# Two-layer image tower on one core: the last block of the first mixture added by one-hot products, nested conditional blocks, value tiles inside the first attention's loop, embedding by chunks

### What is the reference?

```python
h = tok(x, W)                                   # 576 tokens x 256, from 768 features
h = h + attention0(layernorm(h))                # 16 images x 36 tokens, 16 heads, causal
h = h + mixture0(layernorm(h))                  # 8 experts, 2 of them for each token, and a shared one
h = h + x0_plus_attention1(layernorm(h))        # with a second layernorm inside, and its own residual
h = h + mixture1(layernorm(h))                  # 9 experts, 2 of them for each token
# mixture: top 2 of sigmoid(x @ gate.T + bias), weights normalised over the two,
# sum over the chosen experts e of weight_e * expert_e(x)
```

### Which lines change?

The last block of the first mixture is no longer added by an indirect DMA. VectorE builds five one-hot tiles from the token numbers of the block, TensorE multiplies them with the block's result into five PSUM tiles, and the next layernorm adds these to the rows read back, which now hold all blocks but the last. The conditional blocks are nested, with an `Else` that runs the last one. The 46 fillers become 8. In the first attention the value tiles of a pair are made two pairs ahead inside the loop, and the scores have one PSUM buffer rather than two. The embedding finishes chunk by chunk for all tiles rather than tile by tile for the last three chunks; ten fillers stand behind it, and the query and key products of the first half wait for all five transposed tiles. The first two layernorms' normalisation now trails by five tiles in all cases.

```diff
-LAG = (4, 5, 5, None, 5)
-EARLY = (5, 9)
+LAG = 5
+SCORE_DEPTH = (1, 2)
+LAST_ON_CHIP = (True, False)
...
-            for b in range(ALWAYS - 1, BLOCKS[L]):
-                if b < BLOCKS[L] - 1:
-                    with eng.If_cmp(used, b + 1, 'IS_GT'):
-                        step(b, b % 2, b)
-                with eng.If_eq(used, b + 1):
+            def rest(b):
+                if b == BLOCKS[L] - 1:
+                    step(b, b % 2, b)
+                    return
+                with eng.If_cmp(used, b + 1, 'IS_GT'):
+                    step(b, b % 2, b)
+                    rest(b + 1)
+                with eng.Else():
                     step(b, b % 2, BLOCKS[L] - 1)
+            rest(ALWAYS - 1)
...
+                def last(b):
+                    if not LAST_ON_CHIP[L]:
+                        add(b)
+                    g.wait_ge(s_add[L], 16 * (b if LAST_ON_CHIP[L] else b + 1))
+                    if L == 0:
+                        g.sem_inc(s_added, 1)
...
-                for i in range(0 if L else IMGS):
...
+                    for p in range(2):
+                        values_in(2 * p)
+                        values_in(2 * p + 1)
+                        scores(p)
...
                     if i < PAIRS - 2:
                         scores(i + 2)
+                        if L == 0:
+                            values_in(2 * i + 4)
+                            values_in(2 * i + 5)
...
                     if not more:
                         pe.wait_ge(s_xtev[L], min(b + 2, BLOCKS[L]))
+                        if LAST_ON_CHIP[L]:
+                            add_last(b, par)
+
+                def add_last(b, par):
+                    pe.wait_ge(s_hot, 2)
+                    pe.wait_ge(s_yev[L], b + 1)
+                    for t in range(NT):
+                        n = ROWS[t]
+                        mm(PS[0:n, t, 0:D], hot[:, t, 0:n], ys[par], start=True, stop=True).then_inc(s_last, 1)
...
-            for k in range(3):
+            for k in range(6):
                 pe.wait_ge(in_patch[k], 32)
                 for t in range(NT):
-                    embed(k, t)
...
+            keep_busy(10, 6)
+            transposes_ln(0, xln, fill=2, bank=6)
             attention(0, 0)
...
             experts(0)
-            keep_busy(46, 3)
-            transposes_ln(3, xln2, fill=2)
+            keep_busy(8, 6)
+            transposes_ln(3, xln2, fill=1, bank=6)
             attention(1, 3)
...
+                    if LAST_ON_CHIP[L] and k == BLOCKS[L] - 1:
+                        v.wait_ge(s_hot, 1)
+                        for t in range(NT):
+                            last = TS(hot[:, t, :], const("iota"), float(P * (t + 1)), token[:, b:b + 1], ALU.add,
+                                      ALU.is_equal)
+                        last.then_inc(s_hot, 1)
                     v.wait_ge(s_down[L], b + 1)
...
             def summed(t):
+                n = ROWS[t]
                 v.wait_ge(s_back[t], 16)
+                v.wait_ge(s_last, t + 1)
+                return TT(h[0:n, t, :], PS[0:n, t, 0:D], h[0:n, t, :], ALU.add)
```

More of the change, by code:

```diff
@@ L132, in tower @@
         vraw = [dims(R1[0:108, 2432 + 1024 * i:2432 + 1024 * (i + 1)], 4, HEADS, DH) for i in range(2)]
-        ctxT = dims(R1[:, 2304:2304 + 2 * TOK], 2, TOK)
+        ctxT = [xnT, dims(R1[:, 2304:2304 + 2 * TOK], 2, TOK)]
         prob = [x_t[:, 576 * i:576 * (i + 1)] for i in range(2)]
@@ L156, in tower @@
         xbT = [dims(R2[:, 512 + 256 * i:512 + 256 * (i + 1)], 2, P) for i in range(2)]
+        hot = dims(R1[:, 3584:3584 + NT * P], NT, P)
+        token = rt[:, 400:400 + max(BLOCKS)]
         braw = R1[:, 0:96]
@@ L178, in tower @@
         V_BANK = (4, 5, 7)
+        V0_BANK = (2, 3)
         ctx_ps = dims(PS[:, 6, 0:HEADS * VW], HEADS, VW)
@@ L186, in tower @@
         s_clear, s_zero = sem("s_clear"), sem("s_zero")
-        s_braw, s_bsplit, s_bdram, s_bplace, s_sel = (sem(n) for n in ("s_braw", "s_bsplit", "s_bdram", "s_bplace", "s_sel"))
+        s_braw, s_bsplit, s_bdram, s_sel = (sem(n) for n in ("s_braw", "s_bsplit", "s_bdram", "s_sel"))
         s_dve = sem("dve_chain")
-        s_embed, s_h0 = sem("s_embed"), sem("s_h0")
+        s_embed = sem("s_embed")
         s_ve = [None if k == 3 else sem(f"s_ve_{k}") for k in range(5)]
@@ L199, in tower @@
         s_pt, s_ptev, s_pv, s_norm = sem2("s_pt"), sem2("s_ptev"), sem2("s_pv"), sem2("s_norm")
-        s_ct, s_ctev, s_proj, s_res, s_hb = sem2("s_ct"), sem2("s_ctev"), sem2("s_proj"), sem2("s_res"), sem2("s_hb")
+        s_ct, s_ctev, s_proj, s_hb = sem2("s_ct"), sem2("s_ctev"), sem2("s_proj"), sem2("s_hb")
         s_logit, s_z, s_sig, s_mask, s_rank, s_onehot, s_found, s_index, s_slots = (
@@ L211, in tower @@
         s_pad, s_ones = sem("s_pad"), sem("s_ones")
+        s_hot, s_last = sem("s_hot"), sem("s_last")
         def block_steps(L, eng, first, step):
@@ L403, in move_blocks, with rest @@
                                              max_val=BLOCKS[L]))
[L404 to L410, removed]
-                        add(b)
[L412 to L419, removed]
+                for b in range(ALWAYS - 2):
+                    gather(b + 3)
+                    add(b)
+                def rest(b):
+                    if b == BLOCKS[L] - 1:
+                        last(b)
+                        return
+                    with g.If_cmp(used, b + 1, 'IS_GT'):
+                        if b + 3 < BLOCKS[L]:
+                            with g.If_cmp(used, b + 2, 'IS_GT'):
+                                gather(b + 3)
+                        add(b)
+                        rest(b + 1)
+                    with g.Else():
+                        last(b)
+                def last(b):
+                    if not LAST_ON_CHIP[L]:
+                        add(b)
+                    g.wait_ge(s_add[L], 16 * (b if LAST_ON_CHIP[L] else b + 1))
+                    if L == 0:
+                        g.sem_inc(s_added, 1)
+                with g.If_cmp(used, ALWAYS, 'IS_GT'):
+                    gather(ALWAYS + 1)
+                add(ALWAYS - 2)
+                rest(ALWAYS - 1)
             g.wait_ge(s_clear, 3)
@@ L437, in _ @@
             move_blocks(0)
-            g.sem_inc(s_added, 1)
             power(2)
@@ L471, in turn_tile, with transposes_ln @@
                 last.then_inc(s_tr[k], 1)
-            def transposes_ln(k, src, gate=None, fill=0):
+            def transposes_ln(k, src, gate=None, fill=0, bank=3):
                 for t in range(NT + 1):
@@ L477, in transposes_ln @@
                         turn_tile(k, src, t)
-                        keep_busy(fill, 3)
+                        keep_busy(fill if t < NT - 1 else 0, bank)
                     if gate is not None and t >= 1:
@@ L490, in logits @@
                 last.then_inc(s_logit[L], 1)
[L492 to L501, removed]
             def attention(L, k_ln):
@@ L515, in attention @@
                         last.then_inc(s_vd, 1)
-                if L == 1:
-                    queries_keys(1, 0)
-                queries_keys(L, 1)
+                items = [(w[L], c, i) for i in range(2) for w in (wq, wk) for c in range(CH[L])]
+                for i, (w, c, half) in enumerate(items):
+                    if i >= 4:
+                        pe.wait_ge(s_qkev[L], i - 3)
+                    for k in range(2):
+                        last = mm(PS[:, i % 4, 0:HALF], w[:, k, c * P:(c + 1) * P],
+                                  xnT[:, k, half * HALF:(half + 1) * HALF], start=(k == 0), stop=(k == 1))
+                    last.then_inc(s_qk[L], 1)
                 def scores(p):
                     pe.wait_ge(s_kb[L], CH[L] * (p + 1))
-                    if p >= 2:
-                        pe.wait_ge(s_sadd[L], p - 1)
+                    if p >= SCORE_DEPTH[L]:
+                        pe.wait_ge(s_sadd[L], p + 1 - SCORE_DEPTH[L])
                     else:
-                        pe.wait_ge(s_qkev[L], 4 * CH[L])
+                        pe.wait_ge(s_qkev[L], len(items))
                     for u in range(2):
@@ L529, in scores @@
                             at = (2 * p + par) * PATCHES
-                            last = mm(PS[64 * par:64 * par + PATCHES, 2 * (p % 2) + u, 0:HB * PATCHES],
+                            last = mm(PS[64 * par:64 * par + PATCHES, 2 * (p % SCORE_DEPTH[L]) + u, 0:HB * PATCHES],
                                       qT[part, c, at:at + PATCHES], kb[p % 2][part, c, par, :],
@@ L533, in scores, with values_in @@
                     last.then_inc(s_scores[L], 1)
+                def values_in(i):
+                    if i >= 2:
+                        pe.wait_ge(s_vev[0], i - 1)
+                    for k in range(2):
+                        last = mm(PS[0:108, V0_BANK[i % 2], 0:64],
+                                  x3[k][:, i, :, :].rearrange("p r q -> p (r q)"), wv[0][:, k, :],
+                                  start=(k == 0), stop=(k == 1))
```

(62 more changed lines are left out.)

### What does the profiler show before the change?

One profiled execution on the slowest core, in us unless ns is written; L12 is line 12 of the kernel. 1 busy time (PEld: TensorE's weight loads), 2 busy tenths in 40 slices (PEclk: granted clock), 3 DMA queues, 4 the chain that ended last, 5 costly groups with the idle time before them and its releaser, 6 DMA issues.

```text
span 442.6 us, 6699 instructions
## 1 busy us (share of the span) xinstructions
PE 408.8 (92%) x2276; PEld 274.7 (62%) x2277; DVE 173.9 (39%) x459; ACT 87.1 (20%) x201; POOL 124.3 (28%) x110
## 2 busy tenths in 40 slices
PE   8788999999999999999599989999899999999981
PEld 5566666778555656656246556664467777777760
DVE  0448785354111211122052798468223223223330
ACT  1031341550211111111013333230211111111110
POOL 0143311421003322232150974023213233233221
PEclk9979999999999999999799999999999999999997
DMA  8799905900161226111293792193203113113111
GB/s 275 221 434 424 385 2 185 346 2 25 60 245 25 35 36 214 35 25 19 49 377 128 206 429 116 26 375 111 49 0 48 25 24 47 24 25 50 25 16 24
DMA packets 18704, 57.20 MB, mean 129 GB/s; under 512 B 3739, under 2 KB 13740, under 8 KB 16364
## 3 DMA queue, kind: packets, MB, share of 16 engines
q1 hardware_dynamic: 13964, 50.15, 30.1%
q0 software_dynamic: 4704, 6.56, 9.5%
HBM read 50.27 MB, written 6.43 MB: 128 GB/s over the span
## 4 chain that ended last, share of the span: by engine, by line
PE 62%; issue 10%; DVE 10%; DMA 9%; ACT 3%; SPq 3%; POOL 1%; POOLq 0%; DVEq 0%; ACTq 0%
PE psum L710 15%; PE psum L736 11%; DMA out<-phase_buffers,add_index 7%; PE psum L455 5%; PE psum L676 4%; PE psum L583 4%; PE psum L661 4%; PE psum L724 3%; PE psum L605 2%; DVE xln L1026 2%; PE psum L565 2%; PE psum L530 2%; DVE small L1025 2%; DVE xln L1022 2%; PE psum L713 1%
## 5 line engine op out<-in xcount | busy, mean ns | idle before, releaser
L710 PE MATMUL psum<-expert_slots,row_buffers 128*128 x304 | 109.7, 499 | 0.8 <-ACT row_buffers L907 0.5
L736 PE MATMUL psum<-expert_slots,phase_buffers 128*128 x328 | 75.0, 380 | 2.2 <-DVE phase_buffers L1211 2.2
L710 PEld LDWEIGHTS psum<-expert_slots,row_buffers 128*128 128x128 f32 x304 | 55.0, 190 | 31.6 <-issue 12.0
L736 PEld LDWEIGHTS psum<-expert_slots,phase_buffers 128*128 128x128 f32 x328 | 60.4, 190 | 9.9 <-issue 2.7
L914 ACT ACTIVATE phase_buffers<-psum 128x352 f32<-128x352 f32 (+1 forms) x48 | 25.0, 520 | 162.6 <-PE psum L710 89.7
L455 PE MATMUL psum<-ones_bf 128*128 128x512 bf16 x159 | 42.3, 413 | 6.5 <-issue 5.5
L390 POOL DMA_INDIRECT out<-phase_buffers,add_index x14 | 22.2, 1585 | 81.8 <-DVE phase_buffers L1224 81.8
L1224 DVE TENSOR_SCALAR phase_buffers<-psum,slot_weights 128x256 f32<-128x256 f32 x24 | 11.6, 484 | 79.8 <-PE psum L739 52.2
L360 POOL TENSOR_TENSOR expert_slots<-phase_buffers,consts 128x576 f32<-128x576 f32 x24 | 32.6, 1382 | 34.9 <-PE psum L530 21.1
L1204 DVE TENSOR_TENSOR phase_buffers<-phase_buffers,psum 128x352 f32<-128x352 f32 x28 | 14.6, 521 | 58.3 <-ACT phase_buffers L914 58.3
L1211 DVE COPY phase_buffers<-psum 128x512 f32<-128x512 f32 (+1 forms) x48 | 27.1, 606 | 24.6 <-PE psum L724 24.4
(11 more groups left out here) (154 smaller groups left out, 444.9 us busy)
## 6 DMA issues: line engine op xcount, KB each, us to landing
expert_slots<-in_experts SPq DMA_DIRECT2D x9, 2176.0 KB, 9.7
expert_slots<-in_experts SPq DMA_DIRECT2D x9, 2048.0 KB, 17.6
expert_slots<-in_patches SPq DMA_DIRECT2D x6, 288.0 KB, 4.1
phase_buffers<-values SPq DMA_DIRECT2D x12, 144.0 KB
normalized<-xln SPq DMA_DIRECT2D x8, 128.0 KB, 8.7
expert_slots<-in_tok_w SPq DMA_DIRECT2D x6, 128.0 KB, 4.9
attn_bias<-in_attn_bias SPq DMA_DIRECT2D x2, 288.0 KB, 3.4
attn_weights<-in_wo SPq DMA_DIRECT2D x2, 256.0 KB, 8.1
```

The costliest lines, as they stand in the source:

```text
L710: last = mm(PS[:, bank, 0:seg], xbT[par][:, c, :], W[:, bass.ds(off, seg)], start=(c == 0), stop=(L == 1 and c == 1))
L736: last = mm(y, actT[:, f * P:(f + 1) * P], W[:, bass.ds(e * SLOT + base + f * D, D)], start=(f == 0), stop=(L == 1 and f == FCH[L] - 1))
```

### How fast was the old version?

| | us |
|---|---|
| median of 3 runs | 442.22 (441.69 to 442.82) |
| profiled execution | 444.55 |
| its span in the trace | 442.6 |

### What did the forecast say?

TensorE was taken to decide at the hand-over (issue, then 46 fillers), with the last add's data path beneath. The sum: 442.2 - 9 (hand-over) - 1 (first attention) = about 432.2 us, range 428.5 to 437.0.

### Did it help?

New time over old: 0.9726, so faster.

The change took the median from 441.96 to 430.08 us (four runs each); the ratio is 0.9726, with a 95% interval of 0.9707 to 0.9746. The profiled execution after took 429.82 us with a span of 428.0 us. The profiled execution before, at 444.55 us, is the longest on record of its kernel, so the two traces lie 14.6 us apart where the medians lie 11.9 us apart; stages read from the two traces add up to the larger number.

The account below looks back on a forecast made before the run.

Parts of the forecast that it names:

- about 9 were forecast: Hand-over from first mixture to second layer: first transpose near 220.5 rather than 230.48, about 10 us less; 9 in the sum.
- The last add leaves the path, and the sum is read back six microseconds earlier: Hand-over: the add before starts at 207.43, so read-back comes about six microseconds earlier, while TensorE works on the last block.
- The one-hot products take about 2 us, and the layernorm about 5 us to its first tile: Hand-over: five one-hot products add about 2 us, five VectorE additions about 2 us; layernorm's first normalised tile needs about 5.
- the transposes then follow VectorE: Second layer's start: transposes go at VectorE's pace rather than at once, returning a microsecond or less of the gain.
- If eight fillers and a shorter way out of the conditionals are over by then: Hand-over: condition for the first transpose near 220.5 and about 10 us less; TensorE must be free by then.
- The strongest way to the other side: Nest's exit gives back five of ten; first attention's pairs at 5 us cost ten more: 444 us; slower by over 0.3%: 0.04.
- A microsecond in the first attention: Value pass shrinks from 12.5 to about 5 us, six pairs grow by some 0.8 us; a microsecond gained.
- The embedding as even, the end half a microsecond at most: Embedding's new order counted as neither gain nor loss; the kernel's end gains half a microsecond at most.

### Why was the prediction right?

The forecast of 432.2 us was 2.1 us above the 430.08 us measured, and the gain lay where it was sought: the hand-over from the first mixture to the second layer shrank by 11.9 us in the traces, where about 9 were forecast. By the runs the gain is made of three parts. The nested conditionals alone take the kernel before from 442 to 437.4 us. With the nest there, adding the last block on chip is worth another 4.7 us (434.6 without it, 429.9 with it). Between these two runs (437.4 and 434.6) lie 2.8 us, for the shorter filler run and the front of the kernel together. The shorter filler run alone was worth 2.6 us on the kernel before, but there it took away what the nest takes away too, so the two gains cannot be added.

The main cause of the outcome is TensorE's way out of the conditional blocks, on which the rest hangs: with the conditionals put back side by side and all else kept, the add on chip among it, the kernel took 442.9 us, no less than before the change. TensorE then stood 13.45 us behind its last product and ran nothing; two packets of instructions came in meanwhile.

- *The last add leaves the path, and the sum is read back six microseconds earlier.* Right: the read-back was issued at 218.44 before and at 208.58 after, 9.9 us earlier, of which 2.8 us came from the front of the kernel (207.43 to 204.65 for the add that it now waits for), 6.0 us from leaving out the last add, and about 1.1 us from GpSimd's shorter way from the landing to the signal.
- *The one-hot products take about 2 us, and the layernorm about 5 us to its first tile.* Both were near: the products took 2.54 us, and VectorE needed 3.6 us from its first addition at 211.40 to the first normalised tile at 215.00. This step was sized too long: the forecast had 6 us from the first statistics (214.5) to the first transpose (220.5), and 3.6 us were measured (211.85 to 215.45). With the 2.7 us of the front taken off, the statistics came when forecast and the transpose 2.4 us earlier. That the transposes then follow VectorE cost 0.3 us (4.4 us from the first of them to the value products, 4.1 before), forecast as a microsecond or less.
- *"If eight fillers and a shorter way out of the conditionals are over by then."* The condition was met: TensorE went from the one-hot products to the fillers without a pause. It was treated as a side condition, though, with no reason given why it would hold: in this the forecast was lucky. A way out that did not get shorter was priced at the 5.46 us of the kernel before. The runs showed that this price is not fixed: 5.46 us before, 9.13 us with the one-hot products in the skipped copies and the expert weights held back, 13.45 us when the read-back comes earlier and brings these weights forward into the same microseconds. Without the nest the add on chip, the fewer fillers and the new front together gained nothing, and were 3.4 us slower than the kernel before with 8 fillers alone (442.9 against 439.5 us).
- *The strongest way to the other side: the nest costs as much to leave as it saves.* It did not: the nest alone gained 4.4 us.
- *A microsecond in the first attention.* The pairs grew from 3.3 to 4.03 us, by 0.7 where 0.8 was forecast, and the value pass shrank from 12.6 us (32.14 to 44.77) to 4.7 us (30.66 to 35.40). From the first value product to the end of the last pair's products that is 1.3 us less in the traces. The front as a whole shows 2.8 us (the last addition ahead of the second layernorm at 73.07 rather than 75.86), but such a number moves with the clock: the run with the same front and the last block by DMA had it at 71.09, without the stretch of 40 to 44 us at a granted clock of 0.57 that the profile after has. The last block's expert products ended at 211.5 to 212.6 us in the three traces with the old front and at 208.0 to 210.0 us in the four with the new one, so the forecast's one microsecond was too small: about 2.7 us were gained. With the new attention and the old embedding they ended at 208.99, which points to the attention and not to the embedding.
- *The embedding as even, the end half a microsecond at most.* Both right: with the old embedding put back alone the kernel took 430.5 us (four executions from 428.65 to 431.55), and from the last indirect add to the end it is 8.84 us before and 8.31 us after. The half microsecond did not reach the total: from the second attention's value products to the end both traces take 208.2 us.

What stays open: the value pass was not put back alone, so its part of the 2.8 us is read from traces only; in the traces the hand-over (11.9 for 9) and the front (2.7 for 1) together came out 4.6 us larger than forecast and in the medians 2.1 us, since the trace before lay 2.6 us above its median, and how that divides between the two is not known; and whether the second packet of instructions in the gap of 9.13 us is due to the longer skipped copies was not tried.

### What carries over to other kernels?

Code that is skipped was not free here: where an engine has to pass over many unrolled conditional bodies, look for "issue" with no work on that engine and for instruction packets in the DMA view of that window, and nest the conditions so that the body taken last is followed by the exit. Before a transfer is brought forward, look at what it will run beside; here an earlier read-back released the expert loads into the microseconds in which TensorE passed over the skipped bodies. A filler run behind such a gap can be too long as well: cutting the fillers alone gained 2.6 us and closing the gap alone 4.4 us, and with both done the shorter path of the data gained 4.7 us more. So take both out together and see which path decides then.

### What did the runs show of the hardware?

- Passing over unused conditional blocks (10 of 16 were used) cost TensorE 5.46 us on nearly idle queues, 9.13 us with longer bodies and the weights held back, and 13.45 us with expert weights in flight; VectorE passed over as many bodies of its own with about a microsecond lost. The page of the kernel before has 24 packets of 0.39 MB in the instruction queue q8, that is 16 KB each. The Trainium skill, "Runtime: NRT & Kernel Launch", section "Instruction fetch mechanics", says that instructions are fetched in blocks of 16 KiB by DMA, ahead and in sequence, and that a taken branch to a block that is not there stalls the engine until it is fetched. The traces agree in the size, 16 KB a packet, and have one packet inside the gap of 5.46 us and two inside those of 9.13 and 13.45 us. Which engine a packet of q8 belongs to the trace does not tell (ScalarE has the same conditionals), and TensorE starts again only 2.4 to 2.9 us behind the last packet of a gap; that the gaps are fetches is inferred from these times and not shown. Of code that streams in, the same section of the Trainium skill says that the cost of crossing a block is mostly hidden. Whether TensorE came to these blocks in sequence or by a branch the trace does not tell.
- The granted clock followed the gaps: over the 13.45 us without work it was 0.68, and 0.50 (1.2 GHz) from 226.5 to 230 us, where the eight fillers took 3.59 us; in the kernel after, where TensorE came to them from the one-hot products, it was 1.00 (2.4 GHz) and they took 1.90 us. So a gap on TensorE was paid for again in the work behind it.
